# A four-direction state-space block: the picture's end reordered, its last barrier replaced by named waits, and the carried state added directly behind the mix

### Which function is being tuned?

```python
xp = x + einsum('chw,oc->ohw', POS, pos_proj_w)
local = gelu(depthwise_conv3x3(xp, local_w))
for i in range(4):                       # four scan orders of the pixels
    u = take(seq, PERMS[i])
    z, xBC, dt = split(u @ W_in[i])      # 256, 384 and 8 columns
    xBC = silu(causal_conv(xBC, 4 taps)) # gives x (8 heads of 32), B and C (64 each)
    dt = softplus(dt + dt_bias)
    h_t = exp(dt*A) * h_(t-1) + dt * x_t B_t ;  y_t = h_t C_t + D x_t
    y = rmsnorm(y * silu(z)) * norm_w @ W_out[i]
wts = sigmoid(gelu(mean(stacked) @ se_w1 + se_b1) @ se_w2 + se_b2)
fused = (stacked * wts).sum(branches)
proj = gelu(groupnorm(einsum('bihw,oi->bohw', concat, proj_w)) * gamma + beta)
return x + fused + proj
```

### Which lines change?

The second barrier of each picture is gone: where a buffer is reused, the engine waits on a semaphore for the stores, evacuations or loads that concern it. The next picture's first tile (projections, taps, silu, load of C) is done inside the picture's end. The projection there uses two banks in place of four, the order of its pieces is changed on all engines, the casts to bf16 move from VectorE and GpSimd to ScalarE, and the copies of the next picture's rows are spread. In a tile, VectorE adds the carried state of chunks 1 and 2 directly behind their mix, and TensorE's output of a chunk takes heads 4 to 7 before it waits for that state.

```diff
@@ run_tiles
-            for t in range(-2, TILES + 2):
+            for t in range(TILES + 2):
@@ chunk_out
-            pe.wait_ge(S["s_upd"], chunk_no(b, t, c) + 1)
             pe.wait_ge(S["m_ready"], chunk_no(b, t, c) + 1)
-            for h in range(HEADS):
+            for h in (4, 5, 6, 7, 0, 1, 2, 3):
                 q = h % 4
+                if h == 0:
+                    pe.wait_ge(S["s_upd"], chunk_no(b, t, c) + 1)
@@ dve_body
             for c in range(CPT):
                 tb, cb = lagged(t, c, 1)
-                carry_state(dve, b, tb, cb)
+                if c < 2:
+                    carry_state(dve, b, tb, cb)
...
                 mix_chunk(dve, b, t, c)
+                if c in (1, 2):
+                    carry_state(dve, b, t, c)
                 if c == 2:
                     join_edges(dve, b, t + 1)
@@ pe_project_out: banks 0 to 3 become B_Q = (0, 4)
-            if q >= 4:
-                pe.wait_ge(S["proj_evac"], TPD * b + q - 3)
+            if q >= 2:
+                pe.wait_ge(S["proj_evac"], TPD * b + q - 1)
@@ pe_post
+            pe_project_out(pe, b, 0)
+            step(pe, b, 1)
+            mm.matmul(bank(B_R, 0, BRANCHES), ones[:, :], small[:, 0:5], start=True, stop=True)\
+                .then_inc(S["post_step"], 1)
             pe_project_dt(pe, b + 1)
-            step(pe, b, 1)
-            mm.matmul(bank(4, 0, BRANCHES), ones[:, :], small[:, 0:5], start=True, stop=True)\
-                .then_inc(S["post_step"], 1)
-            for q in range(4):
+            for q in range(1, 4):
                 pe_project_out(pe, b, q)
             pe_turn_weights(pe, b + 1)
-            for q in range(4, 6):
-                pe_project_out(pe, b, q)
+            pe_first_tile(pe, b + 1, 0)     # project_xbc j = 0, 1
             pe_spread_last(pe, b + 1)
-            for q in range(6, 8):
+            pe_project_out(pe, b, 4)
+            pe_first_tile(pe, b + 1, 1)     # project_xbc j = 2, project_z 0, 1
+            for q in range(5, 8):
                 pe_project_out(pe, b, q)
...
+            pe.wait_ge(S["proj_evac"], TPD * b + TPD)
+            pe.wait_ge(S["fuse_step"], 8 * b + 6 + 2)
+            pe.wait_ge(S["dec_ready"], b + 2)
@@ act_post
+            evac_proj(act, b, 0)
             act_softplus(act, b + 1)
-            evac_proj(act, b, 0)
+            evac_proj(act, b, 1)
             act_logs(act, b + 1)
-            evac_proj(act, b, 1)
             act_gaps(act, b + 1)
+            act_cast(act, b + 1, 0)
             evac_proj(act, b, 2)
+            act_cast(act, b + 1, 1)
             evac_proj(act, b, 3)
+            act_cast(act, b + 1, 2)
             act_keep_weights(act, b + 1)
+            first_tap(act, b + 1, 0, 0)
+            first_tap(act, b + 1, 0, 1)
+            act_decays(act, b + 1)
             evac_proj(act, b, 4)
-            evac_proj(act, b, 5)
-            act_decays(act, b + 1)
-            evac_proj(act, b, 6)
-            evac_proj(act, b, 7)
-            nc.scalar.preload_act_table_set(GELU)
+            first_tap(act, b + 1, 0, 2)
+            act.wait_ge(S["spilled"], 16 * SPILLS * (b + 1) + 16 * SPILLS)
+            settle(act)
+            silu_tile(act, b + 1, 0, 0, GELU)
+            for q in range(5, 8):
+                evac_proj(act, b, q)
@@ dve_post
-            dve_steps(dve, b + 1)
-            add_branch(dve, b, 0)
+            for n in range(3):
+                add_branch(dve, b, n)
+            dve_steps(dve, b + 1)
             dve_weights(dve, b + 1)
-            dve_carried_parts(dve, b + 1)
-            for n in range(1, BRANCHES):
-                add_branch(dve, b, n)
+            dve_rests(dve, b + 1)           # the remainders only; ScalarE casts (act_cast)
+            add_branch(dve, b, 3)
+            dve_first_tile(dve, b + 1)      # clear the edges, nine taps of tile 0
+            add_branch(dve, b, 4)
@@ pool_post
-            pool_sum_parts(pool, b + 1)
+            rows_of_next(pool, b, 0)        # waits proj_ready 2n + 2, copies a quarter of the rows
+            rows_of_next(pool, b, 1)
             pool_end_directions(pool, b + 1)
-            pool.wait_ge(S["proj_ready"], TPD * b + TPD)
...
-            copy_rows(pool, b + 1)
+            rows_of_next(pool, b, 2)
             pool.wait_ge(S["fuse_step"], 8 * b + 6 + 2)
...
+            rows_of_next(pool, b, 3)
@@ sp_post
+            load_weights(sp, b + 1, 0)
             sp_prep(sp, b + 1)
             load_first(sp, b + 1)
...
-            sp.wait_ge(S["stored"], 64 * b + 64)
-            settle(sp)
@@ act_program, dve_program (the loop over pictures)
             with act.Fori(0, BATCH) as b:
+                act.wait_ge(S["stored"], 32 * b + 32)
+                first_tap(act, b, 1, 0)
                 run_tiles(act, b, act_body)
-                bar(act, b, 0)
+                bar(act, b)
                 act_post(act, b)
-                bar(act, b, 1)
```

More of the change, by code:

```diff
@@ L154, in build @@
         CONVS = XBLK * (TILE + EDGE)
-        convs = arena2[:, 0:2 * CONVS].rearrange("p (o j t) -> p o j t", o=2, j=XBLK)
-        sq = arena2[:, 2 * CONVS:2 * CONVS + 2 * TILE]
+        convs = [n.rearrange("p (j t) -> p j t", j=XBLK) for n in (conv0[:, :], arena2[:, 0:CONVS])]
+        sq = arena2[:, CONVS:CONVS + 2 * TILE]
+        rbc = arena1[:, 3200:3200 + TILE]
         st_new = ps[:, 512 * B_Y + 256:512 * B_Y + 256 + CHUNK]
@@ L202, in barrier, with bar @@
             settle(eng)
-        def bar(eng, b, n):
-            barrier(eng, SETUP_BARS + b * BATCH_BARS + n)
+        def bar(eng, b):
+            barrier(eng, SETUP_BARS + b)
         def alive(t):
@@ L369, in sp_body @@
             past = (tile_no(b, t - 1) + 1) * CPT
+            if t == 0:
+                load_out_weights(sp, b, 0)
             if 0 <= t < TILES - TPD and t % TPD == W_AT:
                 load_weights(sp, b, t // TPD + 1)
+                load_out_weights(sp, b, t // TPD + 1)
             if alive(t) and alive(t + 1):
@@ L386, in sp_body, with load_c @@
             if alive(t + 1):
-                sp.wait_ge(S["silu_done"], tile_no(b, t + 1) + 1)
-                settle(sp)
-                if alive(t):
-                    sp.wait_ge(S["c_loaded"], 16 * tile_no(b, t + 1))
-                    settle(sp)
[L393 to L396, removed]
+                load_c(sp, b, t + 1)
+        def load_c(sp, b, tile):
+            sp.wait_ge(S["silu_done"], tile_no(b, tile) + 1)
+            settle(sp)
+            if alive(tile - 1):
+                sp.wait_ge(S["c_loaded"], 16 * tile_no(b, tile))
+                settle(sp)
+            if alive(tile - 2):
+                sp.wait_ge(S["b_done"], CPT * tile_no(b, tile - 1))
+                settle(sp)
+            sp.dma_start(c_of(tile % 2), xs_of(tile % 2)[64:128, 2, :]).then_inc(S["c_loaded"], 16)
         def load_x(sp, b):
@@ L412, in load_weights, with load_out_weights @@
                     settle(sp)
-                sp.wait_ge(S["w_loaded"], 48 * (DIRS * b + d))
+                sp.wait_ge(S["w_loaded"], 32 * (DIRS * b + d))
                 settle(sp)
-            to_x, to_z, to_o = w_of(d)
-            for dst, src in ((to_x, a["W_in"][d, :, INNER:INNER + CONV]), (to_z, a["W_in"][d, :, 0:INNER]),
-                             (to_o, wo_d[d])):
+            to_x, to_z = w_of(d)[0:2]
+            for dst, src in ((to_x, a["W_in"][d, :, INNER:INNER + CONV]), (to_z, a["W_in"][d, :, 0:INNER])):
                 sp.dma_start(dst, src).then_inc(S["w_loaded"], 16)
+        def load_out_weights(sp, b, d):
+            if d > 0:
+                sp.wait_ge(S["wo_loaded"], 16 * (DIRS * b + d))
+                settle(sp)
+            sp.dma_start(w_of(d)[2], wo_d[d]).then_inc(S["wo_loaded"], 16)
         def load_first(sp, nb):
-            load_weights(sp, nb, 0)
             load_cs(sp, 0, 0)
@@ L492, in sp_program @@
                 run_tiles(sp, b, sp_body)
-                bar(sp, b, 0)
+                bar(sp, b)
                 sp_post(sp, b)
-                bar(sp, b, 1)
-            sp.wait_ge(S["w_loaded"], 48 * (DIRS * BATCH + 1))
+            sp.wait_ge(S["stored"], 32 * (BATCH + 1))
+            sp.wait_ge(S["upper_stored"], 32 * (BATCH + 1))
+            sp.wait_ge(S["w_loaded"], 32 * (DIRS * BATCH + 1))
+            sp.wait_ge(S["wo_loaded"], 16 * DIRS * BATCH)
+            sp.wait_ge(S["c_loaded"], 16 * (TILES * BATCH + 1))
             sp.wait_ge(S["cs_loaded"], 16 * CS_LOADS * (TILES * BATCH + 1))
@@ L593, in weights_here @@
             if tile % TPD == 0:
-                pe.wait_ge(S["w_loaded"], 48 * (DIRS * b + tile // TPD + 1))
+                pe.wait_ge(S["w_loaded"], 32 * (DIRS * b + tile // TPD + 1))
         def project_out(pe, b, t, tile, odd):
@@ L602, in project_out @@
             wo_ = w_of(tile // TPD)[2]
+            if tile % TPD == 0:
+                pe.wait_ge(S["wo_loaded"], 16 * (DIRS * b + tile // TPD + 1))
             for m in range(2):
@@ L622, in project_xbc @@
```

(113 more changed lines are left out.)

58 lines of the change are left out of this document (23 added, 35 removed).

### What did one profiled run look like?

The page is one execution under the profiler, slowest core; times in us unless marked ns, Lnnn a source line. Parts: engine busy times, 40 slices in busy tenths (PEclk is TensorE's granted clock), DMA queues, the critical chain, the costliest instruction groups (busy, mean ns, idle before and its releaser), DMA issues. The chain is left out here.

```text
span 6411.0 us, 130647 instructions
## 1 busy us (share of the span) xinstructions
PE 5390.8 (84%) x37772; PEld 2673.3 (42%) x37772; DVE 4972.9 (78%) x8167; ACT 4624.6 (72%) x6259; POOL 3689.7 (58%) x5632
## 2 busy tenths in 40 slices
PE   3888878888788887888878888788887888878887
PEld 1444434444344443444434444344443444334443
DVE  3887768876788767887678876788767887678876
ACT  2887748877488765887658885688756877478784
POOL 3666626666366654666546665466744666446664
PEclk8999989999899998999989999899998999989998
DMA  1112111121111111121111211112111121111211
GB/s 50 39 38 51 32 58 35 39 51 39 52 38 37 48 41 51 38 50 37 39 50 38 51 36 40 49 39 50 35 51 41 38 50 36 46 44 37 52 35 57
DMA packets 265920, 278.52 MB, mean 43 GB/s; under 512 B 78470, under 2 KB 230838, under 8 KB 264118
## 3 DMA queue, kind: packets, MB, share of 16 engines
q1 hardware_dynamic: 265142, 269.45, 15.3%
HBM read 199.51 MB, written 36.18 MB: 37 GB/s over the span
## 5 line engine op out<-in xcount | busy, mean ns | idle before, releaser
L1162 DVE SCALAR_TENSOR_TENSOR arena<-ps,taps,arena 128x512 f32<-128x512 f32 x2304 | 1720.3, 747 | 107.8 <-ACT arena L897 52.6
L1110 DVE SCALAR_TENSOR_TENSOR arena<-ps,gm 128x1024 f32<-128x1024 f32 x1024 | 1247.6, 1218 | 325.1 <-ACT ps L819 304.0
L1357 POOL TENSOR_TENSOR gm<-xbg,const 128x128 f32<-128x128 f32 x1024 | 468.4, 457 | 1387.9 <-ACT xbg L813 1387.3
L682 PE MATMUL ps<-arena,xbg 128*32 128x128 f32 x16384 | 688.6, 288 | 537.5 <-DVE st L1100 510.9
L1348 POOL TENSOR_TENSOR ygt<-ygt,y 128x256 f32<-128x256 f32 x1024 | 746.4, 729 | 683.8 <-DVE y L1131 675.0
L819 ACT ACTIVATE ps<-ps 128x1024 f32<-128x1024 f32 x1024 | 1038.1, 1014 | 89.6 <-PE ps L662 89.0
L813 ACT ACTIVATE xbg<-ps 128x448 f32<-128x448 f32 x1024 | 556.3, 543 | 624.8 <-PE ps L651 610.8
L1350 POOL TENSOR_TENSOR ygt<-ygt,gate 128x256 f32<-128x256 f32 x1024 | 873.5, 853 | 80.3
L682 PEld LDWEIGHTS ps<-arena,xbg 128*32 128x32 f32 x16384 | 398.4, 112 | 843.9 <-DVE st L1100 842.2
L897 ACT ACTIVATE arena<-ps,taps 128x512 f32<-128x512 f32 x768 | 519.4, 676 | 278.7 <-PE ps L629 278.3
L1360 POOL TENSOR_TENSOR xw<-xbg,wtab 128x256 f32<-128x256 f32 x1024 | 631.9, 617 | 0.0
(11 more groups left out here) (161 smaller groups left out, 10217.2 us busy)
## 6 DMA issues: line engine op xcount, KB each, us to landing
ecs<-ecs_d SPq DMA_DIRECT2D x2056, 64.0 KB, 2.3
csr<-cs_d SPq DMA_DIRECT2D x2056, 3.0 KB
c_low<-xs SPq DMA_DIRECT2D x256, 128.0 KB, 2.2
xp<-in_x_dram SPq DMA_DIRECT2D x9, 2048.0 KB, 13.1
arena<-in_x_dram SPq DMA_DIRECT2D x8, 2048.0 KB, 7.5
out_dram<-arena SPq DMA_DIRECT2D x32, 512.0 KB, 2.8
csl<-cb_d SPq DMA_DIRECT2D x514, 12.0 KB
ecs_d<-xs SPq DMA_DIRECT2D x9, 512.0 KB, 2.6
```

The lines of the kernel that those rows point to most:

```text
L682: mm.matmul(ps[32 * q:32 * q + 32, 512 * (B_Y + h // 4):512 * (B_Y + h // 4) + CHUNK], buf(xbg, c, 448)[:, HEAD * h:HEAD * h + HEAD], mix[ ...
L1110: nc.vector.scalar_tensor_tensor(mix[:, c % 2], decay.rearrange("p (h t) -> p h t", h=HEADS), HUGE, buf(gm, c, CHUNK).unsqueeze(1).broadca ...
L1162: nc.vector.scalar_tensor_tensor(acc, bank(B_X[j]), tap_weight(i, j, k), acc, ALU.mult, ALU.add)\
```

### How long did it take before?

| | before |
|---|---|
| time, median of 3 runs | 6398.82 us |
| profiled execution, its own time | 6413.12 us |
| span of its profile | 6411.0 us |
| mean granted TensorE clock | 0.932 |
| TensorE busy | 5390.8 us, 84% |
| VectorE busy | 4972.9 us, 78% |
| ScalarE busy | 4624.6 us, 72% |
| GpSimd busy | 3689.7 us, 58% |
| nine taps of a tile, VectorE line 1162 | 2304 of 747 ns, 1720.3 us |
| idle of VectorE before the carried state, line 1100 | 297.1 us, 276.1 of it for TensorE line 671 |
| idle of TensorE before a chunk's output, line 682 | 537.5 us, 510.9 of it for VectorE line 1100 |

### Did it help?

The edit saved 3.7% of the run time.

The changed kernel took 6165.22 us (median of 4 runs, 6161.94 to 6171.68) against 6401.99 us (median of 4, one run more than the 6398.82 us above); the ratio is 0.9633, with a 95% interval of 0.9609 to 0.9657. Its profiled execution took 6165.61 us, with a span of 6163.8 us, against 6411.0 us before.

A forecast was written before the change was run, and what follows sets the result against it. The prediction took the serial seam between pictures and VectorE's nearly continuous program order in the tile loop to set the time. 6399 less 130 (seams) and 140 (tiles) gave about 6125 us, range 6020 to 6240 us.

The forecast's parts named there:

- The seam: Between pictures: 23.1 us from last sum to first chunk's copy becomes 3 us; net 17 to 20 us, about 130 us.
- The price inside the end: Picture's end: nine taps cost VectorE 6.7 us, TensorE's share fits 11.6 us of slack; aggregate 0 to 3 us later.
- The tile: Chunk 3: adding carried state behind the mix removes most of VectorE's 1.12 us stall; 0.55 us of 256 tiles, 140 us.
- The strongest way to slower: Tile loop: moved additions stall VectorE 0.75 us twice per tile, adding 380 us, near 6640 us; slower by over 1% 0.04.

### Why was the prediction right in its sum and wrong in one step?

The main cause of the outcome is two things. The serial stretch between pictures, from VectorE's last sum to ScalarE's first decay, shrank from 24.4 to 3.0 us, 150 us in seven seams, and the launch lost 17 us more. The tiles lost 84 us because TensorE no longer pauses before the output of chunk 2, for which it needs the carried state, and so keeps its clock more often. The kernel went from 6402 to 6165 us.

The seam: right, and a little too small. The forecast took 23.1 us from the last sum to the first chunk's copy, estimated 3 us after, and allowed 17 to 20 us net at seven seams, 130 us. Measured were 2.1 us by the same marks, and 20.9 us net: 21.4 us less the 0.5 us by which an end grew. The launch, which prepares the first tile too, had been left out: 17 us. With the last barrier of each picture put back alone the seams were 13.5 us, so that barrier and preparation are about half each. The barrier costs more than the 7.1 us that stand between the last sum and the next work in the rows. By the rows of that run it also keeps TensorE from running ahead: the next picture's projection started 7.2 us behind the last sum, where the changed kernel starts it 3.9 us ahead of the sum's end.

The price inside the end: right. The forecast let the aggregate of the group norm come 0 to 3 us later, five more products of TensorE and nine more taps of VectorE included. The ends took 83.4 us in the mean against 83.0.

The tile: the sign was right, the step wrong. The forecast said that TensorE's 1.40 us wait for the state of chunk 2 runs on through its queue into VectorE's 1.12 us stall, and that adding the state directly behind the mix takes most of that stall off every tile: 0.55 us of 256 tiles, 140 us. Measured were 84 us, and in steps at full clock nothing at all: 20.30 us before and 20.32 us after at the same places. At full clock that wait was all but off the chain: TensorE stood 1.22 us in the mean, and VectorE only 0.28 us behind it. In steps with a lowered clock VectorE stood 2.05 us. The 1.12 us of the forecast were read in such a tile, at a granted clock of 0.75, and taken for a queue's delay in all of them. So the wait cost time by the clock. The proof is the kernel before with five needless products in that pause, its order untouched: 6323.85 us, ratio 0.9875 (0.9859 to 0.9892), its time at 1.2 GHz in tiles 2 to 30 down from 392.5 to 71.7 us and its tiles 83.3 us shorter. What stall there was at full clock came back in another place: VectorE's wait before its mix rose from 325 to 541 us, nearly all for ScalarE's decay of chunk 3, behind the silu of the next tile with its table loads.

The tile term was mis-sized by that step, 140 us for 84. In tiles 2 to 30 the steps lost 126 us; the first two tiles of the pictures gave back 28 us, since they now run at a lower clock (0.75 against 0.82 in the second picture), and the last tile of a picture 14 us, for a reason that wasn't followed. The forecast had not thought of either. The strongest way to slower, two stalls of 0.75 us per tile with no gain, did not come. A part of it is real: with the early addition but TensorE's wait still before all eight heads the kernel took 6245 us, no better than the changed kernel without both edits (6246 us), its full-clock steps 0.27 us longer than before.

That the whole came out in the range was in part luck. Nothing in the forecast spoke of the clock, which gave the tiles' gain; the changed kernel without its two edits in the tiles took 6246.14 us, outside the range of 6020 to 6240 us. And two misses of opposite sign offset each other: by the spans, seams and launch less the ends' growth gave 163 us where 130 were forecast, and the tiles 84 where 140 were. That is 23 us too much gain, the larger part of the 40 us by which 6125 us was too low. The rest is that the medians differ by 237 us and the profiled spans by 247, 4 us of rounding in the sum, and a median before that moved up by 3 us with its fourth run.

### What carries over to other kernels?

Before a wait in one traced repetition is priced over all of them, look at the granted clock of that repetition and compare it with one at full clock: a stall seen behind a pause may be the clock's, and then moving the wait gains only if the pause goes. A cheap test is to fill the pause with work that does nothing, shorter than the pause. Serial seams between rounds (barrier, landing of stores, preparation of the first piece) were worth nearly their full length here and could be priced from a few rows, less the 28 us by which the first two tiles behind them grew; a barrier also holds back the engine that could run ahead.

### What did the runs show of the hardware?

- TensorE's single wait of 1.2 to 1.5 us (means) in a tile goes with 93 of the 96 halvings of its clock in tiles 2 to 30, which begin around it, and filling it kept the clock up: 392.5 us at 1.2 GHz before, 71.7 us with five products in the pause (1.33 us), none with ten (2.44 us). The Trainium skill, in "TensorE: Matmul & The Clock Gate", section "A second HAM failure mode: psum-queue depth-cycling", tells of a kernel whose short idles between groups of products make the clock go up and down; these runs agree, with a clock that fell 140 times in the kernel before and 56 times with the pause filled.
- The price of a low clock in a loop bound elsewhere was below its face: 126 us shorter steps for 313.6 us less of low clock in tiles 2 to 30 between the kernel before and the changed one, 0.4 us each; 95 us for 320.8 us, 0.3 each, with the pause filled by five products.
- An fp32 product of 64 columns is two instructions, and ten such products took 2.44 us, 0.24 us each, where the pause to be filled was 1.2 to 1.5 us in the mean.
